# Log decays between tokens from cumulative sums and a broadcast DMA in a gated delta-rule layer

## The edit

The kernel forms the cumulative sums of g once, in the setup: two matmuls by the inclusive mask give them as rows (`g_rows`, value heads and chunks on partitions), a transpose gives them as columns, which replace g in `table`. DMAs store the rows in DRAM. For each item one DMA broadcasts the item's 1024 numbers to all 128 partitions of `gm`, which now has two buffers; GpSimd subtracts the column values and clamps the difference to [-1e30, 0], and ScalarE takes one exponential from `gm` into `dec`. The two matmuls of the item, their PSUM use and GpSimd's eight mask products are gone, and the key products wait for the convolution's first step instead of the exponential.

```diff
-        gm = sb("gm", [P, NU, C])
+        gm = [sb(f"gm{p}", [P, NU, C]) for p in range(2)]
+        g_rows = sb("g_rows", [P, HALVES, C])
...
+            for t in range(HALVES):
+                sp.wait_ge(S["rows_copied"], 1)
+                for c in range(NC):
+                    sp.dma_start(g_scr[t * KH:(t + 1) * KH, :].rearrange("k (h c i) -> c (k h) i", h=2, c=NC)[c],
+                                 g_rows[c * VH:(c + 1) * VH, t, :]).then_inc(S["rows_out"], 16)
...
+            def load_rows(a):
+                need(sp, S["d_ready"], a.n - 1)
+                row = a.half * KH + a.k
+                sp.dma_start(gm[a.p][:, :, :].rearrange("p u i -> p (u i)"),
+                             g_scr[row:row + 1, :].to_broadcast([P, NU * C])).then_inc(rows_in[a.p], 16)
...
                     load_wa(Item(a.n + 1))
+                    load_rows(Item(a.n + 1))
...
-            def masked_g(a):
-                need(pool, S["d_done"], a.n * 2)
-                for h in range(2):
-                    for c in range(NC):
-                        pool.tensor_scalar(gm[:, unit(h, c), :], mask_incl[:, :], scalar_of(a, G_, c, h), 1.0,
-                                           ALU.mult, ALU.mult).then_inc(S["gm_ready"], 1)
+            def log_decays(a):
+                rows = gm[a.p][:, :, :].rearrange("p (h c) i -> p h c i", h=2)
+                cols = table[:, G_, a.half * NC:(a.half + 1) * NC, 2 * a.k:2 * a.k + 2].rearrange("p c h -> p h c")
+                pool.wait_ge(rows_in[a.p], a.m * 16 + 16)
+                pool.wait_ge(S["cum_ready"], 1)
+                pool.tensor_tensor(rows, rows, cols.unsqueeze(3).to_broadcast([P, 2, NC, C]), ALU.subtract
+                                   ).then_inc(S["gm_sub"], 1)
+                pool.wait_ge(S["gm_sub"], a.n + 1)
+                pool.tensor_scalar(gm[a.p][:, :, :], gm[a.p][:, :, :], 0.0, LOG_MIN, ALU.min, ALU.max
+                                   ).then_inc(S["gm_ready"], 1)
...
-            def decay(a, h):
-                act.wait_ge(S["d_done"], a.n * 2 + h + 1)
+            def decay(a):
+                act.wait_ge(S["gm_ready"], a.n + 1)
...
-                act.activation(dec[:, h * NC:(h + 1) * NC, :], PB[h][:, :].rearrange("p (c i) -> p c i", c=NC), ACT.Exp
-                               ).then_inc(S["d_ready"], 1)
+                act.activation(dec[:, :, :], gm[a.p][:, :, :], ACT.Exp).then_inc(S["d_ready"], 1)
...
                     evacuate(a, 3)
-                    decay(a, 0)
                 if d is not None:
                     joined128(d)
                 if a is not None:
                     tanh(a, 2)
-                    decay(a, 1)
+                    decay(a)
...
+            dve.tensor_copy(g_rows[:, :, :].rearrange("p t i -> p (t i)"), X[:, 0:HALVES * C]).then_inc(S["rows_copied"], 1)
...
+            dve.tensor_copy(table[:, G_, :, :].rearrange("p c h -> p (c h)"), J[:, 0:NCC * VH]).then_inc(S["cum_ready"], 1)
...
+            for t in range(HALVES):
+                last = mm(X[:, t * C:(t + 1) * C], table[:, G_, t * NC:(t + 1) * NC, :].rearrange("p c h -> p (c h)"),
+                          mask_incl[:, :], start=True, stop=True)
...
+            for t in range(HALVES):
+                last = pe.transpose(J[:, t * P:(t + 1) * P], g_rows[:, t, :], ident[:, :])
...
-            def decay(a, h):
-                pe.wait_ge(S["gm_ready"], a.n * NU + NU)
-                pe.wait_ge(S["conv_start"], a.part(2 + h))
-                mm(PB[h][:, :], mask_after[:, :], gm[:, h * NC:(h + 1) * NC, :].rearrange("p c i -> p (c i)"),
-                   start=True, stop=True).then_inc(S["d_done"], 1)
...
             def k_rows(s):
-                pe.wait_ge(S["d_ready"], n * 2 + 2)
+                pe.wait_ge(S["conv_start"], s.part(3))
...
             def gram(s, i):
-                    pe.wait_ge(S["d_ready"], s.n * 2 + 1)
+                    pe.wait_ge(S["conv_start"], s.part(2))
```

More of the change, by code:

```diff
@@ L53 @@
 GATE_MIN = 0.25
+LOG_MIN = -1e30
 BETA, G_, EXP_G, EXP_REST, EXP_ALL = range(5)
@@ L227, in adaln_block @@
         w_mods = vs_all[:, 0:3, :, :].rearrange("p r u i -> p (r u i)").rearrange("p (k n) -> p k n", k=KD)
-        hn = [flat(b).rearrange("p (c d) -> p c d", c=NC) for b in (gm, lt[1])]
+        hn = [flat(b).rearrange("p (c d) -> p c d", c=NC) for b in (gm[0], lt[1])]
         x1 = flat(dec).rearrange("p (c d) -> p c d", c=NC)
@@ L242, in adaln_block @@
         l_scr = nc.dram_tensor("l_scratch", [NU * NBL, BL * BL], F32, kind="Internal").ap()
+        g_scr = nc.dram_tensor("g_scratch", [HALVES * KH, NU * C], F32, kind="Internal").ap()
         t_scr = nc.dram_tensor("t_scratch", [NU * NBL, BL * BL], F32, kind="Internal").ap()
@@ L253, in adaln_block @@
         aln_ready g_ready g_mul cum_done exp_ready beta_ready
+        cum_rows rows_copied cum_cols cum_ready rows_out rows0 rows1 gm_sub
         x1_half x1_ready gate_done up_done th_ff ff_half ff_ready down_done down_half out_ready out_stored
         wa0 wa1 wc0 wc1
-        head_ready gm_ready proj_done raw_in conv_start conv_tap tail_saved d_done d_ready
+        head_ready gm_ready proj_done raw_in conv_start conv_tap tail_saved d_ready
         th_ready silu_done kk_done kq_done kkm_ready kqm_ready qt_done ssq_ready ssk_ready
@@ L265, in adaln_block @@
         wa_in, wc_in = [S["wa0"], S["wa1"]], [S["wc0"], S["wc1"]]
+        rows_in = [S["rows0"], S["rows1"]]
         def slots(slot):
@@ L318, in half_blocks @@
                 return slice(half * NU * NBL, (half + 1) * NU * NBL), slice(half * SB, (half + 1) * SB)
+            for t in range(HALVES):
[3 more added lines that the diff above has]
+                                 g_rows[c * VH:(c + 1) * VH, t, :]).then_inc(S["rows_out"], 16)
+            sp.wait_ge(S["rows_out"], HALVES * NC * 16)
+            sp.wait_ge(S["ht_psum"], HALVES * KD)
+            def load_rows(a):
[3 more added lines that the diff above has]
+                             g_scr[row:row + 1, :].to_broadcast([P, NU * C])).then_inc(rows_in[a.p], 16)
+            load_rows(Item(0))
             def blocks_out(s):
@@ L443, in head @@
                     pool.memset(raw[:, :, 0:TAIL], 0.0).then_inc(S["head_ready"], 1)
-            def masked_g(a):
-                need(pool, S["ht_psum"], 2 * KD)
-                need(pool, S["d_done"], a.n * 2)
-                for h in range(2):
-                    for c in range(NC):
-                        pool.tensor_scalar(gm[:, unit(h, c), :], mask_incl[:, :], scalar_of(a, G_, c, h), 1.0,
-                                           ALU.mult, ALU.mult).then_inc(S["gm_ready"], 1)
+            def log_decays(a):
[8 more added lines that the diff above has]
+                                   ).then_inc(S["gm_ready"], 1)
             def save_tail(a):
@@ L554, in slot @@
                 if a is not None:
-                    masked_g(a)
+                    log_decays(a)
                 if s is not None:
@@ L908, in _ @@
                               ALU.mult).then_inc(S["g_ready"], 1)
+            dve.wait_ge(S["cum_rows"], 1)
+            dve.tensor_copy(g_rows[:, :, :].rearrange("p t i -> p (t i)"), X[:, 0:HALVES * C]).then_inc(S["rows_copied"], 1)
+            dve.wait_ge(S["cum_done"], 1)
+            dve.wait_ge(S["cum_cols"], 1)
+            dve.tensor_copy(table[:, G_, :, :].rearrange("p c h -> p (c h)"), J[:, 0:NCC * VH]).then_inc(S["cum_ready"], 1)
             dve.wait_ge(S["gates_done"], 1)
@@ L971, in systems @@
                     need(dve, S["q2_done"], n - 2)
-                    dve.wait_ge(S["d_ready"], n * 2 + 2)
+                    dve.wait_ge(S["d_ready"], n + 1)
                     dve.wait_ge(S["sc_ready"], n * 2 + 2)
@@ L1256, in _ @@
             last.then_inc(S["cum_done"], 1)
+            for t in range(HALVES):
+                last = mm(X[:, t * C:(t + 1) * C], table[:, G_, t * NC:(t + 1) * NC, :].rearrange("p c h -> p (c h)"),
+                          mask_incl[:, :], start=True, stop=True)
+            last.then_inc(S["cum_rows"], 1)
+            pe.wait_ge(S["rows_copied"], 1)
+            for t in range(HALVES):
+                last = pe.transpose(J[:, t * P:(t + 1) * P], g_rows[:, t, :], ident[:, :])
+            last.then_inc(S["cum_cols"], 1)
             pe.wait_ge(S["gate_step"], 3)
@@ L1266, in _ @@
             pe.wait_ge(S["exp_ready"], 2)
+            pe.wait_ge(S["cum_ready"], 1)
             def project(a, i, k):
@@ L1496, in slot @@
                     chunk_out(c, 3)
-                if a is not None:
-                    decay(a, 0)
                 if d is not None:
```

## What the kernel has to compute

```python
g = -exp(A_log) * softplus(h @ W_a + dt_bias)
def step(state, inp):                 # one token of the scan
    q_t, k_t, v_t, g_t, b_t = inp
    state = state * exp(g_t)[..., None, None]
    kv_pred = einsum('bhk,bhkv->bhv', k_t, state)
    delta = b_t[..., None] * (v_t - kv_pred)
    state = state + einsum('bhk,bhv->bhkv', k_t, delta)
    out_t = einsum('bhk,bhkv->bhv', q_t, state)
```

## The kernel as it stood

| what | before |
|---|---|
| median of 3 runs | 1211.77 us (1207.85 to 1319.98) |
| profiled execution, slowest of 8 cores | span 1208.8 us |
| TensorE matmul busy | 1095.4 us (91%) |
| VectorE busy | 866.7 us (72%) |
| ScalarE busy | 794.6 us (66%) |
| GpSimd busy | 563.9 us (47%) |
| chain that ended last | PE 54%, POOL 15%, ACT 11%, issue 10%, DVE 6% |
| PE pb L1288 (the masked products) in that chain | 3% |
| weight load of one item, 512 KB | 3.8 us to landing |

### Profiler output for the unedited kernel

One profiled execution on the slowest core, in us unless ns is written; L12 is line 12 of the kernel. 1 busy time (PEld: TensorE's weight loads), 2 busy tenths in 40 slices (PEclk: granted clock), 3 DMA queues, 4 the chain that ended last, 5 costly groups with the idle time before them and its releaser, 6 DMA issues.

```text
span 1208.8 us, 32295 instructions; the slowest of 8 cores (1195.2 to 1208.8 us)
## 1 busy us (share of the span) xinstructions
PE 1095.4 (91%) x8366; PEld 813.0 (67%) x8366; DVE 866.7 (72%) x2559; ACT 794.6 (66%) x2297; POOL 563.9 (47%) x1131
## 2 busy tenths in 40 slices
PE   5578999999999999999999999999999999888577
PEld 5335677777777777777677777777777777776335
DVE  3466788888888788888879887888887888422132
ACT  1555678787877777878787877777777877333210
POOL 4243226556564646465646474646464656211200
PEclk9877899999999999999999999999999999766779
DMA  4012122222222222222212222222212221140000
GB/s 135 1 33 57 39 60 37 59 41 52 47 42 57 40 56 42 56 42 58 41 37 44 50 41 56 42 58 42 58 40 58 40 56 21 26 148 1 1 0 18
DMA packets 214467, 55.45 MB, mean 46 GB/s; under 512 B 206960, under 2 KB 207216, under 8 KB 213904
## 3 DMA queue, kind: packets, MB, share of 16 engines
q1 hardware_dynamic: 214144, 52.86, 21.1%
q10 hardware_dynamic: 144, 0.52, 0.1%
HBM read 42.21 MB, written 6.95 MB: 41 GB/s over the span
## 4 chain that ended last, share of the span: by engine, by line
PE 54%; POOL 15%; ACT 11%; issue 10%; DVE 6%; DMA 2%; ACTq 1%; POOLq 1%; DVEq 0%; SPq 0%
PE pb L1279 14%; ACT squares L653 4%; PE x_ L1454 3%; PE x_ L1445 3%; PE pb L1288 3%; PE j_ L1423 3%; PE v_ L1346 3%; PE j_ L1416 3%; POOL rs L473 2%; PE x_ L1435 2%; POOL gm L451 2%; PE y L1363 2%; POOL gt L532 2%; PE q_ L1438 2%; DVE lt L977 1%
## 5 line engine op out<-in xcount | busy, mean ns | idle before, releaser
L942 DVE SCALAR_TENSOR_TENSOR cv_th<-raw,conv_par,cv_th 128x512 f32<-128x512 f32 x336 | 253.9, 756 | 30.1 <-ACT cv_th L626 15.3
L1279 PE MATMUL pb<-ht,wa 128*128 128x512 f32 (+1 forms) x512 | 225.2, 564 | 5.9 <-ACT vs L679 5.9
L451 POOL TENSOR_SCALAR gm<-mask_incl,table 128x128 f32<-128x128 f32 x256 | 163.3, 656 | 0.0
L1279 PEld LDWEIGHTS pb<-ht,wa 128*128 128x128 f32 x512 | 90.1, 196 | 70.8 <-issue 68.8
L1049 DVE SCALAR_TENSOR_TENSOR states<-states,table,x_ 128x128 f32<-128x128 f32 x256 | 77.0, 340 | 76.0 <-PE x_ L1454 75.5
L1040 DVE SCALAR_TENSOR_TENSOR rn<-x_,table,vs 128x128 f32<-128x128 f32 x256 | 80.3, 345 | 62.0 <-PE x_ L1435 58.9
L1005 DVE TENSOR_TENSOR solve_tmp<-blocks,tinv 64x15 f32<-64x15 f32 (+7 forms) x480 | 101.0, 210 | 31.2 <-POOL tinv L512 6.7
L1008 DVE TENSOR_TENSOR tinv<-tinv,solve_tmp 64x15 f32<-64x15 f32 (+7 forms) x480 | 101.1, 211 | 23.0 <-DVE solve_tmp L1005 0.5
L748 ACT ACTIVATE us_end<-x_,sca 128x128 f32<-128x128 f32 x256 | 80.1, 364 | 49.7 <-PE x_ L1445 46.8
L625 ACT ACTIVATE raw<-pb 128x512 f32<-128x512 f32 x112 | 66.7, 595 | 61.0 <-PE pb L1279 60.3
L469 POOL TENSOR_SCALAR ss<-sums 128x4 f32<-128x4 f32 x32 | 15.3, 477 | 194.0 <-ACT squares L653 194.0
(11 more groups left out here) (189 smaller groups left out, 2471.3 us busy)
## 6 DMA issues: line engine op xcount, KB each, us to landing
wa<-w_qkv SPq DMA_DIRECT2D x32, 512.0 KB, 3.8
wc<-w_c SPq DMA_DIRECT2D x16, 512.0 KB, 3.8
l_scratch<-lt SPq DMA_DIRECT2D x128, 32.0 KB, 1.7
l_diag<-lt SPq DMA_DIRECT2D x128, 32.0 KB, 2.0
t16t<-t_scratch SPq DMA_DIRECT2D x32, 128.0 KB, 2.7
t16t_diag<-t_scratch SPq DMA_DIRECT2D x128, 32.0 KB, 2.1
blocks<-l_scratch SPq DMA_DIRECT2D x64, 32.0 KB, 2.1
t_scratch<-tinv SPq DMA_DIRECT2D x64, 32.0 KB, 1.9
```

Source lines behind the costliest of these rows:

```text
L451: pool.tensor_scalar(gm[:, unit(h, c), :], mask_incl[:, :], scalar_of(a, G_, c, h), 1.0, ALU.mult, ALU.mult).then_inc(S["gm_ready"], 1)
L942: dve.scalar_tensor_tensor(out=cv[:, i, :], in0=raw[:, i, TAIL - j:TAIL - j + TOK], scalar=conv_par[:, a.k, i, j:j + 1], in1=cv[:, i, :], ...
L1279: last = mm(PB[i % 2][:, 0:tokens.stop - tokens.start], wa[a.p][:, k, i * P:(i + 1) * P], ht[a.half][:, k, tokens], start=(k == 0), stop=( ...
```

## Timing with the edit

Slower: a run takes 5.0% more time than it did.

| what | before | after |
|---|---|---|
| ratio | 1 | 1.0502 (95% interval 1.0422 to 1.0583) |
| fastest run | 1207.85 us | 1266.26 us |
| profiled execution, slowest core | 1208.8 us | 1264.6 us |

The change makes the kernel 5% slower; the profiled executions differ by 55.8 us. Two of the four runs of each kernel were disturbed and are left out of the ratio, which is why the medians of all runs (1265.88 and 1288.04 us) lie closer together than it.

The account below looks back on a forecast made before the run. TensorE's queue was taken to set the steady pace. Of 55 us removed, 41 were kept; less 4 for the setup, the time falls from 1211.8 to about 1174 us, range 1152 to 1200.

Parts of the forecast that it names:

- the exchange: On GpSimd, eight products (5.2 us an item) become a subtraction and a clamp (3.5 and 1.3 us), as much as before.
- The expected gain: On TensorE, removing two masked products per item frees about 55 us of throughput, of which three quarters, 41, are kept.
- the pace-setter: In the steady stretch, 120 to 1060 us, TensorE's own queue sets the pace, busy 905.67 of 940 us.
- The 3% of the chain: The chain holds the two masked products with only 3%, some 36 us, taken as one bound of the gain.
- The setup: Setup gains two matmuls, two transposes, two copies and their waits, estimated at 4 us.
- The broadcast hides: The row broadcast, 512 KB an item like the weight load (3.8 us to landing), should hide one item ahead.
- the opposing way that was named: Broadcast queues before solver transfers, subtraction holds GpSimd: 1279 us if nothing hides it, 1225 if most; slower over 2%: 0.07.
- Its other half: The long subtraction holds GpSimd when the key scalars are due, part of each item's 3.8 us loss against 1.7 gained.

## Looking back

### Why the prediction was wrong

**The main cause.** The prediction said that GpSimd trades eight products of 656 ns for one subtraction and one clamp, "as much as before", and so put the exchange at nothing. For GpSimd's own time that holds, it even fell from 163.3 to 109.2 us. The step failed because it priced the operations by GpSimd's own time only, and not by what they hold up on VectorE and behind them in GpSimd's queue. The subtraction is what made the kernel slower: with it alone left out the ratio went from 1.050 to 1.004, and the 25 steady items (6 to 30 of the 32, counted from 0 by the first projection of each) went from 822.3 to 785.4 us, against 783.6 before the change.

By TensorE's waits most of this is a hold on VectorE. The 128x1024 subtraction reads two tensors in SBUF for 2.1 us, and VectorE's operations beside it that also read two from SBUF stand still: a solver operation of 0.2 us took 1.93, and over the kernel such operations lost 52.9 us beside the subtraction. It falls into VectorE's chain of the chunk steps, and TensorE's wait for `rn`, the right side that VectorE forms in each of them, rose from 5.9 to 49.9 us. Added to the kernel before, with its result unused, the same operation raised that wait to 42.0 us and made that kernel 1.046 times as long.

Operations on VectorE that read one input from PSUM were not held: twelve state updates beside the subtraction lost 0.1 us together. The Trainium skill, "GPSIMD Engine Reference", section "Specifications", states that GpSimd's SBUF interfaces are shared with VectorE and contend with VectorE instructions that have two SBUF inputs; the trace agrees, by the 1.93 us above for an operation with two and the 0.1 us for those with one.

The hold is not the whole of it. With a power of 128x11 numbers in place of the subtraction, which takes 2.32 us and touches hardly any memory, the 25 items took 805.5 us, 20 more than without. There TensorE waits 24.5 us for the state, whose masking stands behind in GpSimd's queue. Two clamps of about the subtraction's length, added to the kernel before, cost 5 to 6% with half of the hold, and VectorE's wait for GpSimd's start of the solver rose from 6.7 to 46.7 us. How the subtraction's 37 us divide is therefore known only roughly: some 20 come with a bare delay of its length, and some 17 more with the hold. The two need not add, since in the kernel with the subtraction TensorE waits only 7.5 us for the masked state. Why GpSimd's delay costs time now, although its eight products took longer before the change, was not tried.

Part of either loss is TensorE's clock. Before the change the 25 items ran at 2.4 GHz throughout, with the subtraction 30.7 us of them were at 1.2 GHz, and without it 1.7. What the clock takes of the 37 us was not separated.

**The expected gain.** The prediction took TensorE's queue for the pace-setter in the steady stretch, with 905.67 of 940 us busy, and kept 41 of 55 us for the removed matmuls. With the subtraction and the clamp both left out, so with nothing of GpSimd's log decays in the way, the ratio was 0.994 and the 25 items fell by 11 us, from 783.6 to 772.5. In a window of 600 us TensorE's idle time rose from 17.5 to 35.5 us. The removed matmuls lay where TensorE would otherwise have waited for the updated and masked state and for the joined inverses: the wait ahead of the matmul that reads them is 28.0 us without the removed ones and was 6.0 with them. The 3% of the chain that these matmuls held was no lower bound for the gain, since other waits took their place.

**The setup and the filling.** The setup was estimated at 4 us and cost 5.8 on core 1. Another 9.6 us came in the first six items, in which the pipeline fills, where the prediction had nothing. These are the windows from 40 to 210 us of core 1, before and after (busy us and instructions of TensorE, its weight loads, VectorE, ScalarE and GpSimd, then TensorE's granted clock, DMA share and GB/s):

```profile
40.00:210.00 170.00, 140.60 (x889) 95.35 (x889) 121.54 (x348) 108.88 (x300) 65.35 (x154) 0.88 0.21 40
```
```profile
40.00:210.00 170.00, 129.52 (x779) 90.17 (x779) 123.22 (x311) 96.59 (x249) 53.73 (x96) 0.78 0.28 58
```

TensorE's mean granted clock is 0.78 instead of 0.88, because more of the stretch is at 1.2 GHz (71 us of items 0 to 5, before 41), with TensorE busy 129.52 us instead of 140.60. As the median of the cores the filling took 178.6 us in the changed kernel, 164.8 before, and 175.5 without both of GpSimd's operations. But in the last of these six cores, and in the changed kernel four, were granted a clock of 0.81 for 70 to 113 us of it, which no core of the kernel before was. On the cores without that the filling took 164.1 to 167.7 us before, 175.2 to 177.3 with the change and 166.6 and 167.2 without GpSimd's two operations. So by these few cores most of this loss goes with GpSimd's operations as well, and no run was made for it alone.

**What held.** The broadcast hides, apart from 11.0 us in two waits of GpSimd, nearly all of it the first (10.7 us): it lands in 4.7 us an item ahead, and the solver's blocks still land in 1.7 and 2.0 us. So of the opposing way that was named, the queue of transfers did nothing. Its other half, a long subtraction that keeps GpSimd from the key scalars, came near the truth but named the wrong sufferer: VectorE's wait for those scalars ahead of the triangular systems stayed at 14.0 us (13.5 before), and what waited was TensorE, for `rn` and the masked state.

### What to carry to other kernels

A GpSimd operation that reads SBUF is to be priced on VectorE too: look at what VectorE runs in that place of the schedule, and whether those operations read two tensors from SBUF. Look also at what stands behind it in GpSimd's own queue. Cutting the subtraction into eight pieces did not help here (ratio 1.048): part of the loss moved into GpSimd's queue and part to the clamp behind. And an engine that is 96% busy is not proof that its time is the pace: before counting removed work as gain, look at what the next instruction on that engine would wait for.

### What the hardware showed unexpectedly

- The hold is not limited to two-input operations of GpSimd. Beside the clamp of 128x1024 (one tensor, 1.2 us) VectorE's operations took 25.6 us longer than their fast time, over 50 of them, in the run without the subtraction. But beside 128x128 operations with one tensor and a scalar for each partition (the subtraction as eight of these) it was 6.9 us over 410. Of the solver's operations 143 began while one of these ran: they lost 1.7 us, where they would have lost 94 by standing still until its end.
- It works both ways: when the subtraction was cut into eight pieces of 128x128, these had a median of 400 ns and a mean of 663. The 153 of 256 that ran beside VectorE's convolution steps, which read two tensors from SBUF, had a mean of 841, all others took 392 to 506.
- GpSimd's `tensor_scalar` of 128x128 with a per-partition scalar took at least 709 ns with subtract and add, in place, where the mask products with two multiplications took at least 365 ns (the shortest in each trace). Why was not tried.
